# Routed experts reordered on the chip, and their results collected token tile by token tile on GpSimd

### What does this kernel compute?

```python
def _L1_ffn_ref(x, gate_w, w1, w2, w3, sw1, sw2, sw3, expert_bias):
    BS, SLEN, DIM, HID, E, TOPK = (4, 512, 512, 448, 8, 2)
    xf = x.reshape(bs * slen, dim)
    scores = jax.nn.softmax((xf @ gate_w).astype(jnp.float32), axis=-1)
    _, sel = jax.lax.top_k(scores + expert_bias[None, :], TOPK)
    top_scores = jnp.take_along_axis(scores, sel, axis=1)
    flat_sel = sel.reshape(-1)
    counts = jnp.bincount(flat_sel, length=E).astype(jnp.int32)
    order = jnp.argsort(flat_sel, stable=True)
    token_idx = order // TOPK
    routed_in = xf[token_idx] * top_scores.reshape(-1)[order][:, None]
    h = jax.nn.silu(jax.lax.ragged_dot(routed_in, w1, counts)) * jax.lax.ragged_dot(routed_in, w3, counts)
    routed_out = jax.lax.ragged_dot(h, w2, counts)
    out = jax.nn.silu(xf @ sw1) * (xf @ sw3) @ sw2
    return out.at[token_idx].add(routed_out).reshape(bs, slen, dim)
# x = x + tanh(g_ffn[1]) * _L1_ffn_ref(layernorm(x), ...)
```

### What was edited?

Once the router's choices are counted, VectorE finds the largest of the experts 2 to 6 and swaps it with expert 6, in the table of tile counts, in the starts of the experts' rows, and in the list from which GpSimd reads whose weights to load next. From the running counts up to each token tile (one more matmul) it also works out, for each token tile, how many routed tiles must be stored before its results, and those of all token tiles ahead of it, are there (`need_i`). GpSimd, having prepared the last weights, goes through the token tiles: it waits for those stores, fetches the tile's two rows per token, and adds and stores the token tile before. ScalarE now multiplies by the gate when it evicts a result, so the adds need no scalar. VectorE's adds at the end and SyncE's stores of the output are gone.

```diff
+FIRST, SWAP = 2, E1 - 2
@@ SyncE, end
-            for t in range(0, TT, 2):
-                sp.wait_ge(s_x4, t + 2)
-                sp.dma_start(out_v[:, t:t + 2, :], xres[:, t:t + 2, :]).then_inc(s_out, 16)
-            sp.wait_ge(s_out, 16 * TT // 2)
+            sp.wait_ge(s_dst[0], (TT + NT1 + 1) // 2 * 16)
+            sp.wait_ge(s_dst[1], (TT + NT1) // 2 * 16)
+            sp.wait_ge(s_out, 16 * TT)
@@ GpSimd, the weights' loads
-                        w_raw(idx + 1, p)
+                        w_raw(nxt, p)
...
+            def expert_at(place):
+                return pool.value_load(order_i[0:1, bass.ds(place, 1)], min_val=0, max_val=E1 - 1) + 1
...
-                w_all(idx, slot, last + TT, last + TT, more)
+                w_all(idx, slot, last + TT, last + TT, expert_at(idx) if more else None)
@@ GpSimd, end
-            last = pool.value_load(tend1_i[0:1, E1 - 2:E1 - 1], min_val=1, max_val=NT1 - 1)
-            half = (last + TT + 1) // 2
-            for i in range(2):
-                pool.wait_ge(s_dst[i], half * 16)
+            def add_results(t):
+                for f in (2 * t, 2 * t + 1):
+                    pool.wait_ge(s_rsc[2 + f % 6], 16 * (2 * TT // 8 + f // 6 + 1))
+                low, high = fetched[2 * t % 6], fetched[(2 * t + 1) % 6]
+                pool.tensor_tensor(low, low, high, ALU.add).then_inc(s_cna, 1)
+                pool.wait_ge(s_cna, NU + t + 1)
+                pool.wait_ge(s_sha, t + 1)
+                pool.tensor_tensor(xres[:, t, :], xres[:, t, :], low, ALU.add).then_inc(s_x4, 1)
+                pool.wait_ge(s_x4, t + 1)
+                pool.dma_start(out_v[:, t, :], xres[:, t, :]).then_inc(s_out, 16)
+
+            for t in range(TT):
+                n = pool.value_load(need_i[0:1, t:t + 1], min_val=1, max_val=NT1)
+                pool.wait_ge(s_dst[0], (n + TT + 1) // 2 * 16)
+                pool.wait_ge(s_dst[1], (n + TT) // 2 * 16)
                 alone(None)
-            for t in range(TT):
-                pool.indirect_dma_start(fin_low[:, t, :], None, y1_dram,
-                                        bass.IndirectOffsetOnAxis(ap=slr[:, 0, t:t + 1], axis=0)).then_inc(s_yg[t % 4], 16)
-            for i in range(2):
-                pool.wait_ge(s_dst[i], 16 * ((TT + NT1 + 1 - i) // 2))
-            for t in range(TT):
-                if t >= 8:
-                    pool.wait_ge(s_x4, t - 7)
-                pool.indirect_dma_start(fin_high[:, t % 8, :], None, y1_dram,
-                                        bass.IndirectOffsetOnAxis(ap=slr[:, 1, t:t + 1], axis=0)).then_inc(s_rsc[t % 8], 16)
+                wait(pool, s_x4, t - 2)
+                for k in range(2):
+                    f = 2 * t + k
+                    pool.indirect_dma_start(fetched[f % 6], None, y1_dram,
+                                            bass.IndirectOffsetOnAxis(ap=slr[:, k, t:t + 1], axis=0)).then_inc(s_rsc[2 + f % 6], 16)
+                if t >= 1:
+                    add_results(t - 1)
+            add_results(TT - 1)
@@ ScalarE, eviction of a result
-                act.activation(dys[t % 2][:, :], bank[4][:, :], ACT.Copy).then_inc(s_dy, 1)
+                act.mul(dys[t % 2][:, :], bank[4][:, :], gates[:, 3:4]).then_inc(s_dy, 1)
@@ TensorE, after the ranks
+                    pe.matmul(bank[5][:, w + E1:2 * w + E1], ones, upto1[:, :, :].rearrange("p e i -> p (e i)"),
+                              start=True, stop=True).then_inc(s_rank1, 1)
@@ VectorE, places()
+                chain(dve.tensor_tensor(bigm[:, :], nt1[:, :], cst[:, C_EX:C_EX + E1], ALU.add))
+                chain(dve.max(big8[:, :], bigm[:, :]))
+                chain(dve.max_index(bigx[:, :], big8[:, :], bigm[:, :]))
+                dve.tensor_tensor(move[:, 1:2], big8[:, 0:1], nt1[:, SWAP:SWAP + 1], ALU.subtract)
+                chain(dve.tensor_copy(move[:, 0:1], bigx[:, 0:1]))
...
+                chain(dve.scalar_tensor_tensor(out=nt1[:, :], in0=swp[:, :], scalar=move[:, 1:2], in1=nt1[:, :],
+                                               op0=ALU.mult, op1=ALU.add))
...
+                chain(dve.scalar_tensor_tensor(out=tst1[:, :], in0=swp[:, :], scalar=move[:, 2:3], in1=tst1[:, :],
+                                               op0=ALU.mult, op1=ALU.add))
@@ VectorE, results()
+                chain(dve.tensor_copy(order_i[:, :], order_f[:, :]))
+                far = bank[5][:, n + E1:2 * n + E1].rearrange("p (e i) -> p e i", i=TT)
+                chain(dve.tensor_scalar(reach_i[:, :, :], far, float(P - 1), None, ALU.add))
+                chain(dve.tensor_scalar(reach_i[:, :, :], reach_i[:, :, :], 7, None, ALU.logical_shift_right))
+                chain(dve.tensor_scalar(has[:, :, :], far, 0.0, None, ALU.is_gt))
+                chain(dve.tensor_copy(reach[:, :, :], reach_i[:, :, :]))
+                chain(dve.scalar_tensor_tensor(out=reach[:, :, :], in0=tst1[:, :].unsqueeze(2).broadcast_to([P, E1, TT]), scalar=1.0 / P,
+                                               in1=reach[:, :, :], op0=ALU.mult, op1=ALU.add))
+                chain(dve.tensor_tensor(reach[:, :, :], reach[:, :, :], has[:, :, :], ALU.mult))
+                chain(dve.tensor_reduce(need_f[:, :], reach[:, :, :].rearrange("p e i -> p i e"), AX.X, ALU.max))
+                chain(dve.tensor_copy(need_i[:, :], need_f[:, :]))
@@ VectorE, the shared expert's rows, and the end
-                    dve.scalar_tensor_tensor(out=xres[:, i, :], in0=row[:, 0, :], scalar=gates[:, 3:4], in1=xres[:, i, :],
-                                             op0=ALU.mult, op1=ALU.add).then_inc(s_sha, 1)
+                    dve.tensor_tensor(xres[:, i, :], row[:, 0, :], xres[:, i, :], ALU.add).then_inc(s_sha, 1)
             d_hid(TT + NT1 - 1)
-            for t in range(TT):
-                last = dve.scalar_tensor_tensor(out=xres[:, t, :], in0=fin_low[:, t, :], scalar=gates[:, 3:4],
-                                                in1=xres[:, t, :], op0=ALU.mult, op1=ALU.add)
-            chain(last)
-            for t in range(TT):
-                dve.wait_ge(s_rsc[t % 8], 16 * (2 * TT // 8 + t // 8 + 1))
-                dve.scalar_tensor_tensor(out=xres[:, t, :], in0=fin_high[:, t % 8, :], scalar=gates[:, 3:4],
-                                         in1=xres[:, t, :], op0=ALU.mult, op1=ALU.add).then_inc(s_x4, 1)
```

More of the change, by code:

```diff
@@ L67 @@
 C_LANE = C_HALF + 4
-C_H = C_LANE + 4
+C_EX = C_LANE + 4
+C_H = C_EX + E1
 C_H16 = C_H + P
@@ L115, in program @@
         bias8 = keep("bias8", [P, E1])
-        pace = keep("pace", [P, 32])
+        pace = keep("pace", [P, 64])
         wlim = keep("wlim", [P, DC])
@@ L220, in program @@
         tcmp1 = place("tcmp1", [P, 48, E1 - 1], RING + 1024)
-        fin_low, fin_high = run(W_AT, ("fin_low", [P, TT, D]), ("fin_high", [P, 8, D]))
+        bigm, big8, bigx, isl, swp, order_f, order_i, move, need_f, need_i = run(
+            RING, ("bigm", [P, E1]), ("big8", [P, E1]), ("bigx", [P, E1], mybir.dt.uint32), ("isl", [P, E1]), ("swp", [P, E1]),
+            ("order_f", [P, E1]), ("order_i", [P, E1], I32), ("move", [P, 4]), ("need_f", [P, TT]), ("need_i", [P, TT], I32))
+        reach = place("reach", [P, E1, TT], RING + 512)
+        reach_i = place("reach_i", [P, E1, TT], RING + 2560, I32)
+        has = place("has", [P, E1, TT], RING + 3072)
+        fetched = [rows_at[2 + i] for i in range(6)]
         ident = cst[:, C_ID:C_ID + P]
@@ L645, in w_low_of, with w_all @@
                     pool.wait_ge(s_w2, idx + 1)
-            def w_all(idx, slot, ups, downs, more=True):
+            def w_all(idx, slot, ups, downs, nxt=None):
                 pool.wait_ge(s_dup, ups)
@@ L653, in w_all @@
                     w_low_of(idx, p, slot)
-                    if more:
+                    if nxt is not None:
                         alone(idx)
-                        w_raw(idx + 1, p)
+                        w_raw(nxt, p)
                 pool.wait_ge(s_dd, downs)
@@ L659, in w_all @@
                 w_low_of(idx, 2, slot)
-                if more:
+                if nxt is not None:
                     alone(idx)
-                    w_raw(idx + 1, 2)
+                    w_raw(nxt, 2)
             def values(n):
@@ L765, in _ @@
             pool.wait_ge(s_slot1, 2)
-            w_all(2, 1, TT, TT)
+            def expert_at(place):
+                return pool.value_load(order_i[0:1, bass.ds(place, 1)], min_val=0, max_val=E1 - 1) + 1
+            w_all(2, 1, TT, TT, expert_at(2))
             def w_next(idx, slot, more=True):
                 last = pool.value_load(tend1_i[0:1, bass.ds(idx - 3, 1)], min_val=1, max_val=NT1)
-                w_all(idx, slot, last + TT, last + TT, more)
+                w_all(idx, slot, last + TT, last + TT, expert_at(idx) if more else None)
             with pool.Fori(3, E1 - 2, 2) as idx:
@@ L1397, in _ @@
                     pe.matmul(bank[5][:, 0:w], ones, before1[:, :, :].rearrange("p e i -> p (e i)"), start=False, stop=True)
```

(39 more changed lines are left out.)

### What does the profiler show before the change?

One profiled execution on the slowest core, in us unless ns is written; L12 is line 12 of the kernel. 1 busy time (PEld: TensorE's weight loads), 2 busy tenths in 40 slices (PEclk: granted clock), 3 DMA queues, 4 the chain that ended last, 5 costly groups with the idle time before them and its releaser, 6 DMA issues.

```text
span 1312.8 us, 17590 instructions
## 1 busy us (share of the span) xinstructions
PE 1208.3 (92%) x5787; PEld 1011.7 (77%) x5788; DVE 684.3 (52%) x1222; ACT 445.4 (34%) x754; POOL 402.5 (31%) x333
## 2 busy tenths in 40 slices
PE   1999979999999999999999988999999999999960
PEld 1788867777888878887888877888888888888850
DVE  6555358655365655565465567767333333334216
ACT  3333343333245323443344346642222222222210
POOL 2221022000022201321234223246866240018854
PEclk9999989999999999999999998989999999999995
DMA  6822168655669845984866321045645242224457
GB/s 196 285 86 65 64 233 311 250 192 206 244 213 354 309 145 197 359 298 171 287 235 231 123 88 41 33 165 204 221 145 200 80 168 80 80 78 160 146 169 255
DMA packets 72552, 241.74 MB, mean 184 GB/s; under 512 B 8300, under 2 KB 18760, under 8 KB 58792
## 3 DMA queue, kind: packets, MB, share of 16 engines
q1 hardware_dynamic: 50488, 160.12, 33.5%
q0 software_dynamic: 21536, 80.52, 18.3%
q10 hardware_dynamic: 464, 0.27, 0.1%
HBM read 165.13 MB, written 75.76 MB: 183 GB/s over the span
## 4 chain that ended last, share of the span: by engine, by line
PE 79%; DVE 8%; DMA 4%; issue 4%; POOL 3%; ACT 2%; POOLq 0%; ACTq 0%; SPq 0%; DVEq 0%
PE bank L1155 24%; PE bank L1319 18%; PE bank L1183 11%; PE bank L1352 9%; PE bank L1093 4%; PE bank L1113 4%; PE bank L1286 2%; PE bank L1337 1%; DMA xsd<-xs_sorted 1%; PE bank L1139 1%; PE bank L1128 1%; POOL fin_low L785 1%; DVE xres L1933 1%; PE bank L1079 1%; PE bank L1134 1%
## 5 line engine op out<-in xcount | busy, mean ns | idle before, releaser
L1155 PE MATMUL bank<-xTh,G 128*128 128x512 f32 x1024 | 276.0, 396 | 1.5 <-DVE xTl L1612 1.5
L1155 PEld LDWEIGHTS bank<-xTh,G 128*128 128x128 f32 x1024 | 190.7, 188 | 46.0 <-issue 5.8
L1319 PE MATMUL bank<-W,dxh 128*128 (+2 forms) x880 | 205.8, 376 | 7.8 <-DVE dmid L1774 3.6
L1319 PEld LDWEIGHTS bank<-W,dxh 128*128 128x128 f32 x880 | 163.5, 191 | 22.7 <-issue 7.9
L1183 PE MATMUL bank<-DN,bhh 128*128 128x512 f32 x512 | 157.9, 390 | 0.0
L1155 PE MATMUL bank<-xTl,G 128*128 128x512 f32 x512 | 137.1, 390 | 0.0
L1352 PE MATMUL bank<-W,dhh 128*128 (+1 forms) x440 | 126.9, 411 | 1.8 <-ACT dys L999 1.8
L1634 DVE SCALAR_TENSOR_TENSOR bs<-bank,tab,bs 128x512 f32<-128x512 f32 x64 | 46.9, 732 | 148.6 <-PE bank L1155 148.6
L1772 DVE TENSOR_TENSOR dmid<-bank,dsg 128x384 f32<-128x384 f32 x55 | 30.6, 555 | 169.0 <-ACT dsg L989 169.0
L1183 PEld LDWEIGHTS bank<-DN,bhh 128*128 128x128 f32 x512 | 96.2, 188 | 21.5 <-issue 1.9
L1155 PEld LDWEIGHTS bank<-xTl,G 128*128 128x128 f32 x512 | 96.1, 188 | 20.5
(11 more groups left out here) (246 smaller groups left out, 1907.7 us busy)
## 6 DMA issues: line engine op xcount, KB each, us to landing
G<-gate_up_split SPq DMA_DIRECT2D x48, 1024.0 KB, 7.1
DN<-down_split SPq DMA_DIRECT2D x24, 1024.0 KB, 4.9
gate_up_split<-G SPq DMA_DIRECT2D x16, 1024.0 KB, 6.5
wst<-in_L_ffn_w POOLq DMA_DIRECT2D x16, 896.0 KB, 5.4
y_all<-dys SPq DMA_DIRECT2D x55, 256.0 KB, 2.0
xs_sorted<-zero POOLq DMA_DIRECT2D x3, 3328.0 KB, 20.6
xsd<-xs_sorted SPq DMA_DIRECT2D x39, 256.0 KB, 3.0
down_split<-DN SPq DMA_DIRECT2D x8, 1024.0 KB, 4.0
```

The lines of the kernel that those rows point to most:

```text
L1155: mm = pe.matmul(bank[m][:, :], G[:, c % 2, f, h, m, i, :], a[b % 2][:, i, :], start=(n == 0), stop=(n == 3 * DC - 1))
L1319: mm = pe.matmul(bank[o][:, 0:width], a[par][:, k, :], w[:, bass.ds(slot, 1), at + k * step:at + k * step + width].rearrange("p a n -> p ( ...
```

### How fast was the old version?

| | |
|---|---|
| time, median of 3 runs | 1315.38 us (1314.61 to 1324.03) |
| profiled execution: its time, its span | 1314.42 us, 1312.8 us |
| TensorE matmuls busy (share of the span) | 1208.3 us (92%) |
| VectorE busy | 684.3 us (52%) |
| ScalarE busy | 445.4 us (34%) |
| GpSimd busy | 402.5 us (31%) |
| chain that ended last: TensorE, VectorE, DMA, GpSimd | 79%, 8%, 4%, 3% |

### What did the forecast say?

TensorE bounds the kernel until its last matmul, then a bare 41.9 us tail. Token tiles end at 1276 us, padding at 1270.9 + 4 + 2 = 1277; with 1.6 us span to time and some loss, 1280 us, range 1270 to 1370.

### Faster or slower?

The kernel now needs 2.6% less time.

The changed kernel takes 1280.76 us (median of 4 runs, 1278.54 to 1284.08) beside 1314.99 us: a ratio of 0.974 (95% interval 0.971 to 0.977), 34 us. A second set of runs gave 1283.35 us and 0.976 (0.973 to 0.978). The profiled execution has a span of 1279.7 us and took 1281.66 us.

The account below looks back on a forecast made before the run.

Parts of the forecast that it names:

- The largest expert, put next to last, releases about one token tile with each of its tiles.: Routed phase: 16 routed tiles in 132.85 us between the two waits, all of one expert, so nearly every token goes there.
- GpSimd keeps pace.: Routed phase: GpSimd needs about 7.2 us per token tile (fetches, adds, store, waits), a routed tile takes 8.3 us.
- The last expert is likely empty.: End of routed phase: seven experts before it take 35 or 36 tiles, up to 4608 rows for 4096; its three are padding.
- wrong in the way named: Last expert has a few dozen tokens, some in first token tiles; all sixteen wait until near 1269 us: 1387 us; slower 0.30.
- Some 4 us for the added small operations.: Ahead of the scatter: added small VectorE operations delay the last token tile and the padding by some 4 us, an estimate.
- Fetch, add and store of the last token tile take 15 us after its wait, to 1276 us: Kernel's end: last token tile free near 1257.5 us plus some 4 us, then 15 us more, to 1276 us.
- the padding ends beside it at 1277 us: Kernel's end: the last expert's padding tiles end at 1270.9 + 4 + 2 us for the store = 1277 us.
- some loss: Unsized allowance added with 1.6 us between span and time, from 1277 us to the forecast 1280 us.

### Why was the prediction right?

The forecast was 1280 us, faster; 1280.76 us were measured, beside 1314.99 us.

**The main cause** is that the bare tail of 41.9 us after the last routed tile, in which sixteen token tiles were fetched, added and stored with TensorE idle, now runs under the sixteen routed tiles of the largest expert. After the last eviction 2.6 us are left; the last eviction came 6.3 us later than before; 41.9 - 2.6 - 6.3 is 33 us, the difference of the spans. That it takes both halves is shown: with the new order alone the kernel took 1318.7 us (1316.5 us before), with the collection alone, in the old order, 1367.4 us. The order does two things: it makes results ready one token tile after the other, and it has GpSimd through with the weights at 1143.1 us, where in the old order with the same collection it was at 1251.5 us. The forecast named only the first.

**The largest expert, put next to last, releases about one token tile with each of its tiles.** Right. Fourteen of sixteen token tiles began right after a store of a routed tile.

**GpSimd keeps pace.** Right, and needed. The forecast put a token tile at 7.2 us, with two adds at 1.67 us each; back to back, in the run with the collection alone, it took 6.65 us, the adds 1.26 to 1.29 us, against the routed tile's 8.3 us. The difference of 1.65 us agrees with the idle time GpSimd was seen with, 1.7 us for each of those fourteen. With three adds more for each token tile (10.4 us) GpSimd fell behind and the kernel took 1318.6 us, as if nothing had been changed. The Trainium skill, in GPSIMD Engine Reference, section Engine selection, advises VectorE for elementwise adds, GpSimd being about 2 times slower for two inputs. The traces agree in kind: 1.30 us on GpSimd for 128x512, 0.67 us from one start to the next on VectorE in the old tail (10.72 us for sixteen, with a multiply, in the run with the new order alone). Here the slower engine costs nothing, because its time is hidden. No run here tells whether the adds on VectorE, which was busy for 35 of 110 us in that phase, would do as well.

**The last expert is likely empty.** Right: the last token tile waited for the 36th routed tile and for none after it. This was the bet. It came from a count (seven experts fill 35 or 36 tiles, 4096 rows, half a tile lost by each). Had it been wrong in the way named, with tokens of the last expert in the first token tiles, the forecast said 1387 us; the kernel with that wait forced on it took 1391.8 us. The change is good for this routing; it isn't good for every routing.

**Some 4 us for the added small operations.** Too small: 7.1 us on TensorE, 2.4 us for finding and swapping the largest expert, 4.4 us for GpSimd's list of experts and the token tiles' waits (`need_i`), 0.3 us in the step after them. Working out the waits in the routed phase, where TensorE doesn't wait for them, took 3.9 us of it back (the activations behind the first matmuls of the last two shared tiles came 8.56 us apart and not 12.44 us). What stood against it: TensorE reached this phase 0.7 us earlier in that execution, which isn't the change's.

**Fetch, add and store of the last token tile take 15 us after its wait, to 1276 us, and the padding ends beside it at 1277 us.** Right in that both end together, at 1279.4 us in the trace, since both come later by what was added ahead of the routed tiles. But the 15 us were not made up as thought: from the last wait to the last store's issue 9.2 us passed (1263.65 to 1272.81 us), and then came 6.6 us of GpSimd's closing drain, the instruction that ends its queue, of which the forecast, counting fetch, add and store, had nothing. That the two errors cancelled is luck. The padding was not what decided: with two padding tiles left out the kernel took 1283.0 us beside 1283.4 us, because GpSimd's end stood right behind the padding.

**That the sum came within 1 us** is partly luck too. Both ends came 2.4 us later than 1277 us; 1.4 us of that are covered by "some loss", which the forecast added to reach 1280 us and gave no source for, and the median of the runs lies 0.9 us below the profiled execution.

### What carries over to other kernels?

A tail of fetches and adds can go under the matmuls if the last stretch of work releases results evenly, if the engine that collects is through with its other work by then, and if it needs less for one result than the stretch needs to release it; compare those two numbers first (here 6.65 and 8.3 us), then look for who comes after that stretch, because one straggler holds back all (1392 us in place of 1281). Put the bookkeeping for such a scheme where its engine isn't waited for: the same eight small operations cost TensorE 3.9 us in one phase and nothing that shows in the next, although they took VectorE 8.4 us there in place of 2.5 us. When the chain that ended last names one engine, look at the closing drains too before taking that engine's last work out.

### What did the runs show that was not expected?

A kernel that ends on GpSimd paid about 6 us for GpSimd's closing drain: it ended 6.2 us after the end of a last add, and 6.1 us after the end of a last store's issue. Letting another engine issue the last store didn't take it away. The other engines' drains in the changed kernel, 1.9 us on TensorE, 0.9 us on VectorE and 0.7 us on ScalarE, are no such cost: each ended within 0.1 us of its engine's last instruction.

In the kernel before, GpSimd's last work was a fetch, and its drain was on record from 1296.8 to 1311.0 us, 8.3 us past the end of that fetch's issue:

```profile
1301.77 0.95 POOL L792 DMA_INDIRECT fin_high<-y_all,slr  x1 [0.30 <-issue]
...
L76 POOLq DRAIN  x1: 14229/14229/14229, 1296.8 to 1296.8; - x1
```

It was hidden there, because SyncE waited until 1312.4 us for the output's last store; from VectorE's last add (1309.5 us) to the end of that span it was 3.3 us. What the drain waits for no run here tells.
